# Normalisation, convolution and routed low-rank products on eight cores: order of output products, layout of mean and rstd, order of loads

### What does this kernel compute?

```python
x = u                                             # (2, 8192, 4096), float32
x = x + s4(layernorm(x))                          # causal convolution along the last axis + D * input
x = x + ffn(layernorm(x))
def s4(v):                                        # K: a 4096-tap kernel from a 64-state system
    K = real(ifft(c * (k00 - k01 * k10 / (1 + k11))))
    return irfft(rfft(v, 2 * L) * rfft(K, 2 * L))[..., :L] + D[0] * v
def ffn(xf):                                      # 64 experts, top 16, rank 16
    top_vals, top_idx = top_k(xf @ Wr.T, 16)
    G = scatter(softmax(top_vals))
    h = einsum('nd,krd->nkr', xf, A)
    return einsum('nkr,kdr->nd', h * G[:, :, None], B) * 2.0
```

### Which lines change?

- MR holds mean and then rstd, each contiguous, 256 values. For groups 1 to 7 the spread values are loaded into XC, and one GpSimd copy per group reorders them into MR.
- Five output products instead of four stand ahead of the third convolution (k = 2), and the rest are shifted by one; VectorE and ScalarE follow.
- `tensor_p2` takes in convolutions 14 and 15 and A products 13, 14 and 15 at new places; the turns 0 and 1 come later in it, and turn 2 moves behind the next group's first convolution, with pS in place of pY[0] as its bank.
- The skewed load X2 is issued as soon as its row is there, and the two statistics loads UT follow it. Six of the sixteen At pieces are issued during the squares of setup, and ten behind the skewed load. Bt pieces start one chunk later, and the last eight are issued in group 1.
- VectorE's statistics of group 1 are made at chunks 5 to 12 instead of 0 to 7.

```diff
--- before.py
+++ after.py
@@ -126,7 +126,7 @@
     spst, mrl = sem("spread_store"), sem("spread_load")
     s_v, s_a, s_t = sem("setup_dve"), sem("setup_act"), sem("setup_pe")
     v_c0, g_s0, t_s0, v_mr = sem("cast0"), sem("square0"), sem("sums0"), sem("meanrstd0")
-    a_mr = sem("rstd0")
+    a_mr, g_mr = sem("rstd0"), sem("meanrstd_copied")
     t_w1, t_a1, v_w1, v_a1 = sem("wsum_pe"), sem("asum_pe"), sem("wsum_dve"), sem("asum_dve")
     g_xc, g_xn = sem("centred"), sem("normalised")
     t_st, a_st, t_y, v_x1 = sem("state_pe"), sem("state_act"), sem("conv_pe"), sem("x1_dve")
@@ -179,8 +179,8 @@
 
     NM, VAR, LNV, RR, NR, NB, ZZ, RZ, GS = (m_(2 * i, 2) for i in range(9))
     M8A, M8B = m_(18, 8), m_(26, 8)
-    mean0 = bass.AP(MR, 0, [[512, 128], [1, 2], [4, 128]])
-    rstd0 = bass.AP(MR, 2, [[512, 128], [1, 2], [4, 128]])
+    mean0 = MR.ap()[:, 0:256].rearrange("p (t x) -> p t x", t=2)
+    rstd0 = MR.ap()[:, 256:512].rearrange("p (t x) -> p t x", t=2)
     MV, SPR, VE = m_(34, 4), m_(38, 4), m_(42, 2)
 
     def stat_buf(g, i):
@@ -452,25 +452,28 @@
             if g == 0:
                 for c in range(15):
                     vector_x1(v, 0, c)
-                    if c < 8:
-                        vector_bn(v, 1, 2 * c)
-                        vector_bn(v, 1, 2 * c + 1)
-                    if c == 8:
+                    if 5 <= c < 13:
+                        vector_bn(v, 1, 2 * c - 10)
+                        vector_bn(v, 1, 2 * c - 9)
+                    if c == 13:
                         vector_aggr(v, 1)
             else:
                 vector_x1(v, g, 0)
                 vector_x1(v, g, 1)
-                for j in range(4):
+                for j in range(5):
                     vector_y(v, g - 1, j)
-                    if g < LAST and j != 1:
+                    if g < LAST and j in (0, 2, 3):
                         vector_bn(v, g + 1, (1, None, 2, 3)[j])
-                for k in range(2, 14):
+                for k in range(2, 13):
                     vector_x1(v, g, k)
-                    vector_y(v, g - 1, k + 2)
+                    if g < LAST and k == 2:
+                        vector_bn(v, g + 1, 4)
+                    vector_y(v, g - 1, k + 3)
                     if g < LAST:
-                        vector_bn(v, g + 1, k + 2)
-                    if g < LAST and k == 13:
-                        vector_aggr(v, g + 1)
+                        vector_bn(v, g + 1, k + 3)
+                vector_x1(v, g, 13)
+                if g < LAST:
+                    vector_aggr(v, g + 1)
                 vector_x1(v, g, 14)
             vector_x1(v, g, 15)
             if g == 0:
@@ -591,7 +594,7 @@
         else:
             t.wait_ge(a_st, 15 * (g + 1))
         if c < 2 and g:
-            t.wait_ge(a_ht, 4 * (g - 1) + 3 - c)
+            t.wait_ge(a_ht, 4 * (g - 1) + 1 + c)
         elif n >= 2:
             t.wait_ge(v_x1, n - 1)
         if n == 0:
@@ -613,6 +616,7 @@
             if g:
                 t.wait_ge(v_sc, 2 * g)
                 t.wait_ge(v_he, 4 * (g - 1) + 2)
+                t.wait_ge(a_ht, 4 * (g - 1) + 3)
             else:
                 t.wait_ge(v_w1, 1)
         if g == 0:
@@ -645,10 +649,10 @@
 
     def tensor_turn(t, g, e):
         i = 4 * g + e
-        o = (pY[0], pY[1], pY[0], pT)[e]
+        o = (pY[0], pY[1], pS, pT)[e]
         t.wait_ge(v_he, i + 1)
         if e == 2:
-            t.wait_ge(a_ht, 4 * g + 1)
+            t.wait_ge(v_sc, 2 * (g + 1))
         if e == 3:
             t.wait_ge(a_st, min(15 * (g + 1) + 2, 15 * NG))
         for k in range(4):
@@ -694,6 +698,7 @@
                 t.wait_ge(v_a1, 2)
             else:
                 tensor_conv(t, g, 0)
+                tensor_turn(t, g - 1, 2)
                 tensor_conv(t, g, 1)
                 tensor_turn(t, g - 1, 3)
                 tensor_out(t, g - 1, 0)
@@ -702,12 +707,14 @@
                 tensor_aprod(t, g, 1)
                 tensor_out(t, g - 1, 2)
                 tensor_out(t, g - 1, 3)
-                for k in range(2, 14):
+                tensor_out(t, g - 1, 4)
+                for k in range(2, 13):
                     tensor_conv(t, g, k)
-                    tensor_out(t, g - 1, k + 2)
+                    tensor_out(t, g - 1, k + 3)
                     tensor_aprod(t, g, k)
-                tensor_conv(t, g, 14)
+                tensor_conv(t, g, 13)
             tensor_p2(t, g)
+        tensor_turn(t, LAST, 2)
         tensor_turn(t, LAST, 3)
         for j in range(NC):
             tensor_out(t, LAST, j)
@@ -718,20 +725,24 @@
                 if hf == 0:
                     if db == 0 and g:
                         t.wait_ge(v_y, NC * g - 1)
-                    if db == 1 and g:
-                        tensor_conv(t, g, 15)
-                    if db == 3 and g:
-                        tensor_aprod(t, g, 14)
-                    if db == 11 and g:
-                        tensor_aprod(t, g, 15)
-                    if db == 18:
+                    if g:
+                        if db == 2:
+                            tensor_conv(t, g, 14)
+                        if db == 6:
+                            tensor_aprod(t, g, 13)
+                            tensor_conv(t, g, 15)
+                        if db == 11:
+                            tensor_aprod(t, g, 14)
+                        if db == 17:
+                            tensor_aprod(t, g, 15)
+                    if db == 22:
                         t.wait_ge(v_gt, NGT * g + 3)
                         t.wait_ge(a_st, 15 * (g + 1))
                         for k in range(2):
                             m = t.matmul(pT.ap()[0:1, 128 * k:128 * (k + 1)], nmb.ap()[:, k:k + 1],
                                          identb.ap()[:, :], start=True, stop=True, skip_group_check=True)
                         m.then_inc(t_nm, 1)
-                    if db == 26:
+                    if db == 29:
                         t.wait_ge(a_nm, g + 1)
                         for k in range(2):
                             m = t.matmul(pH[k].ap()[:, :], nmrow.ap()[0:1, 0:128],
@@ -741,12 +752,10 @@
                 else:
                     if db == 0 and g:
                         t.wait_ge(v_y, NC * g)
-                    if db == 14:
+                    if db == 24:
                         tensor_turn(t, g, 0)
-                    if db == 18:
+                    if db == 29:
                         tensor_turn(t, g, 1)
-                    if db == 24:
-                        tensor_turn(t, g, 2)
                 m = t.matmul(pH[2 + hf].ap()[:, :], xbt(db, 1), at(db, hf), start=(db == 0), stop=False,
                              skip_group_check=True)
                 if hf == 1 and db % 2 == 1:
@@ -814,28 +823,33 @@
                 for c in range(15):
                     scalar_st(a, 0, c)
                     scalar_xb(a, 0, c)
-                    if c == 9:
+                    if c == 14:
                         scalar_spread(a, 1)
             else:
                 scalar_st(a, g, 0)
+                scalar_turn(a, g - 1, 2)
                 scalar_st(a, g, 1)
                 scalar_turn(a, g - 1, 3)
                 scalar_xb(a, g, 0)
                 sync_store(a, NC * (g - 1))
                 scalar_xb(a, g, 1)
-                for j in range(1, 4):
+                for j in range(1, 3):
                     sync_store(a, NC * (g - 1) + j)
                 for k in range(2, 15):
                     scalar_st(a, g, k)
+                    if k == 2:
+                        for j in range(3, 5):
+                            sync_store(a, NC * (g - 1) + j)
                     scalar_xb(a, g, k)
-                    if k < 14:
-                        sync_store(a, NC * (g - 1) + k + 2)
+                    if k < 13:
+                        sync_store(a, NC * (g - 1) + k + 3)
                     if g < LAST and k == 14:
                         scalar_spread(a, g + 1)
             scalar_xb(a, g, 15)
             scalar_gate(a, g)
-            for e in range(3):
+            for e in range(2):
                 scalar_turn(a, g, e)
+        scalar_turn(a, LAST, 2)
         scalar_turn(a, LAST, 3)
         for j in range(16):
             sync_store(a, NC * LAST + j)
@@ -849,16 +863,19 @@
                 p.wait_ge(a_mr, 2)
             else:
                 p.wait_ge(mrl, 16 * g)
+                p.tensor_copy(MR.ap().rearrange("p (q x) -> p q x", q=4),
+                              bass.AP(XC, 0, [[512, 128], [1, 4], [4, 128]])).then_inc(g_mr, 1)
+                p.wait_ge(g_mr, g)
         if n:
             p.wait_ge(g_xn, n)
-        m3 = bass.AP(MR, 0, [[512, 128], [0, 2], [1, 2], [4, 128]])
-        r3 = bass.AP(MR, 2, [[512, 128], [0, 2], [1, 2], [4, 128]])
-        x3 = XC.ap().rearrange("p (b t x) -> p b t x", b=2, t=2)
-        p.tensor_tensor(x3, ru(n).rearrange("p (b t x) -> p b t x", b=2, t=2), m3, ALU.subtract).then_inc(g_xc, 1)
```

(37 more changed lines are left out.)

### What did one profiled run look like?

The page is one execution under the profiler, slowest core; times in us unless marked ns, Lnnn a source line. Parts: engine busy times, 40 slices in busy tenths (PEclk is TensorE's granted clock), DMA queues, the critical chain, the costliest instruction groups (busy, mean ns, idle before and its releaser), DMA issues.

```text
span 743.3 us, 16143 instructions; the slowest of 8 cores (732.0 to 743.3 us)
## 1 busy us (share of the span) xinstructions
PE 674.2 (91%) x5531; PEld 461.3 (62%) x5531; DVE 344.4 (46%) x753; ACT 231.9 (31%) x483; POOL 426.2 (57%) x309
## 2 busy tenths in 40 slices
PE   2776898949989999899999999999999998999998
PEld 2753453637737675477747675677657773777477
DVE  5344524335564454555544555455445555333433
ACT  1113441214423343223332343243432342333310
POOL 1848994358733783458742882388446864388000
PEclk9897999979999999999999999999999999999999
DMA  8899999976623765066625663276517651343023
GB/s 241 227 183 192 168 157 139 181 220 199 199 72 101 240 214 144 24 213 222 186 67 163 206 213 101 86 241 208 159 47 225 216 171 29 124 148 128 16 84 144
DMA packets 56384, 117.04 MB, mean 157 GB/s; under 512 B 7152, under 2 KB 7280, under 8 KB 55536
## 3 DMA queue, kind: packets, MB, share of 16 engines
q1 hardware_dynamic: 33120, 65.11, 31.0%
q0 software_dynamic: 4752, 17.32, 14.8%
q10 hardware_dynamic: 18432, 33.56, 12.2%
HBM read 99.66 MB, written 33.57 MB: 179 GB/s over the span
## 4 chain that ended last, share of the span: by engine, by line
PE 67%; DVE 9%; DMA 9%; issue 6%; POOL 5%; ACT 2%; DVEq 0%; SPq 0%; ACTq 0%; POOLq 0%
PE pH L676 24%; PE pH L750 11%; PE pH L624 7%; PE pH L625 6%; DMA SG<-ut_in 4%; DMA y_out<-RU 4%; POOL XC L857 3%; PE pH L499 3%; POOL XB L861 2%; PE pT L586 2%; PE pT L587 1%; DVE RU L351 1%; ACT XB L766 1%; PE pY L600 1%; DMA X<-kpb 1%
## 5 line engine op out<-in xcount | busy, mean ns | idle before, releaser
L857 POOL TENSOR_TENSOR XC<-RU,MR 128x512 f32<-128x512 f32 x128 | 195.6, 1528 | 206.4 <-DMA RU<-u_in 108.3
L676 PE MATMUL pH<-hT,Bt 128*128 128x256 bf16 x2048 | 242.3, 273 | 0.0
L861 POOL TENSOR_TENSOR XB<-XC,MR 128x512 bf16<-128x512 f32 x128 | 195.7, 1529 | 32.2 <-POOL XC L857 20.3
L676 PEld LDWEIGHTS pH<-hT,Bt 128*128 128x128 bf16 x2048 | 198.6, 98 | 24.6 <-issue 1.3
L356 DVE TENSOR_TENSOR RU<-pH,RU 128x512 f32<-128x512 f32 x128 | 88.4, 691 | 138.6 <-PE pH L676 138.5
L351 DVE TENSOR_TENSOR RU<-pY,RU 128x512 f32<-128x512 f32 x128 | 87.6, 688 | 103.4 <-PE pY L606 102.3
L750 PE MATMUL pH<-At,XB 128*128 128x512 bf16 x512 | 124.6, 382 | 1.5 <-DVE A1row L479 1.5
L766 ACT CAST XB<-RU 128x512 bf16<-128x512 f32 x128 | 79.1, 618 | 125.6 <-DVE RU L351 115.0
L624 PE MATMUL pH<-At,XB 128*128 128x512 bf16 x256 | 97.3, 380 | 20.4 <-ACT XB L766 20.2
L761 ACT CAST SS<-pT 128x256 bf16<-128x256 f32 x120 | 44.7, 372 | 196.5 <-PE pT L589 131.0
L625 PE MATMUL pH<-At,XB 128*128 128x512 bf16 x256 | 97.4, 381 | 0.0
(11 more groups left out here) (161 smaller groups left out, 704.0 us busy)
## 6 DMA issues: line engine op xcount, KB each, us to landing
y_out<-RU ACTq DMA_DIRECT2D x128, 256.0 KB, 3.5
RU<-u_in SPq DMA_DIRECT2D x112, 256.0 KB, 3.6
SG<-ut_in SPq DMA_DIRECT2D x96, 256.0 KB, 4.1
At<-at_in POOLq DMA_DIRECT2D x16, 512.0 KB, 43.3
Bt<-bt_in POOLq DMA_DIRECT2D x16, 512.0 KB, 34.4
RU<-u_in SPq DMA_DIRECT2D x4, 1024.0 KB, 12.4
UT<-ut_in SPq DMA_DIRECT2D x2, 2048.0 KB, 17.3
MR<-spd SPq DMA_DIRECT2D x7, 256.0 KB, 4.8
```

Of the source, the lines that this page charges most:

```text
L676: m = t.matmul(o[:, b * 256:(b + 1) * 256], Bt.ap()[:, j * 2048 + kb * 256 + b * 128:j * 2048 + kb * 256 + (b + 1) * 128], hT.ap()[:, kb * ...
L857: p.tensor_tensor(x3, ru(n).rearrange("p (b t x) -> p b t x", b=2, t=2), m3, ALU.subtract).then_inc(g_xc, 1)
L861: p.tensor_tensor(xb(c).rearrange("p (b t x) -> p b t x", b=2, t=2), x3, r3, ALU.mult).then_inc(g_xn, 1)
```

### How long did it take before?

| | |
|---|---|
| time, median of 2 | 751.04 us (749.38 to 752.7) |
| time of the profiled execution | 744.8 us |
| its span, slowest core (core 1) | 743.3 us |
| spans of the eight cores | 732.0 to 743.3 us |
| mean granted TensorE clock of core 1 | 0.979 |
| TensorE busy | 674.2 us, 91% |
| TensorE weight loads | 461.3 us, 62% |
| VectorE busy | 344.4 us, 46% |
| ScalarE busy | 231.9 us, 31% |
| GpSimd busy | 426.2 us, 57% |
| moved by DMA | 117.04 MB, mean 157 GB/s |

### What was expected?

The prediction took TensorE to bound the steady passes (81 to 84 of 86 us) and a serial start the first 120 us. Its terms, 6 + 4 + 12 = 22 us, took 751 to 729 us, range 714 to 744.

### Faster or slower?

The edit cost 0.87% of the run time.

| | before | after |
|---|---|---|
| time, median | 747.61 us (22 runs) | 754.88 us (23 runs) |
| ratio after to before | | 1.0087, 95% interval 1.0058 to 1.0115 |
| profiled execution, time | 744.8 us | 753.07 us |
| its span, slowest core | 743.3 us (core 1) | 751.5 us (core 5) |
| granted clock, median of the cores of each die | 0.982, 0.983 | 0.972, 0.973 |

The changed kernel is slower by 0.9%, about 6.5 us. The forecast was 729 us, counted from the 751 us of the first two runs.

What follows compares the result with a forecast made beforehand.

Steps and rivals of the forecast that it cites:

- The skewed load saves 6 us: In the serial start, X2's load from kpb, issued ahead of 4 MB of statistics rows, sheds some 6 of 9.28 us.
- Contiguous mean and rstd bring 4 us: GpSimd's centring and scaling steps, 1.53 us each, get shorter with contiguous operands; counted as 7 us, 4 in expectation.
- The weave hides 12 us over seven passes: Output product ahead of convolution 2, spread products and later turns hide 1.5 to 2 us of TensorE's waits a pass.
- The late A pieces leave room for 10 us: Ten A pieces, issued some 20 us later, end at about 104 us; the first product pass ends near 117.
- The strongest way to the other side: A pieces land behind statistics rows, output weights late: first two passes stall 20 us, steady passes return 6; 765 us.

### Why was the prediction wrong?

The prediction was 729 us, 22 us less than the 751 us of the first runs; the kernel became 0.9% slower (ratio 1.0087, interval 1.0058 to 1.0115).

The main cause of the outcome is the new order of loads and statistics. It lets the weights land late and makes mean and rstd of group 1 late, and the time comes back as waits of TensorE in group 1. With the whole old order of loads and statistics put back, and the contiguous mean and rstd and the new weave kept, the kernel took 0.9938 of the time before (0.9913 to 0.9964), and the stretch from the mean row of group 0 to that of group 1 (a mean row is a small product that TensorE makes once per group) fell from 105.3 to 92.9 us (90.6 before the change). Two things make the loss together:

- The weights come late. The statistics rows and ten of sixteen A pieces both wait for the skewed load, the DMA engines fall to a share of 0.72 at 40 to 60 us, and the last output weight lands at 189 us in place of 153. With the rows' load alone back in its place the share is 1.03 and the stretch 100.2 us; with the A pieces alone back, 1.05 and 101.4 us.
- Mean and rstd come late. The statistics of group 1 are made at chunks 5 to 12, and their spread leaves at 104.8 us, when the convolutions of group 0 are done. GpSimd waits 24.9 us for it. With rows, statistics and spread all back, and the weights late (179 us), the stretch is 94.7 us. With the weights back (154 us) and mean and rstd late (129 us) it is 94.4 us. So either repair is enough; both together are not the sum.

Of the nine kernels, the four in which TensorE idled for 18 to 22 us in that stretch are those in which mean and rstd were back at 123 us or later and the last output weight landed at 169 us or later. In the other five, with only one of the two or neither, it idled 7 to 14 us. The gaps of the DMA engines do not sort them so well. With the last eight output weights alone issued ahead of group 1, the share at 120 to 140 us was 0.98 and the stretch still 104.5 us; with rows, statistics and spread back it was 0.66 there and the stretch 94.7 us. Why the two have to meet is not shown by a run of its own.

A further 4.4 us of the stretch of 14.7 us is TensorE being busy longer (83.4 against 79.0 us) with the same number of products. Its granted clock was 0.83 at 120 to 140 us, in which it had waited for the normalised chunk, where before it was 1.00; over the stretch it was 0.90 against 0.94 (means of eight cores). The clock has the two levels 1.2 and 2.4 GHz, and a share between them is a window with both. The lower clock goes with the longer waits; no run takes the two apart.

Point by point:

- *The skewed load saves 6 us.* It landed at 50 us in place of 58, and TensorE's wait for it fell from 8.2 to 3.6 us (means of the cores), 4.6 us. But this was worth nothing at the end of group 0: the mean row came at 115.0 us with the early load and at 115.4 us with the old order of loads. From the landing of the load to the mean row TensorE waited 6.2 us for normalised chunks with the early load and 0.1 us with the late one (means of eight cores). GpSimd could not follow: it was held for 5.35 us after its second chunk by issuing ten A pieces, and its last chunk of group 0 started at 99.7 us against 100.2 with the late load. What failed in this term is that a shorter wait was counted as saved time without asking for the next supplier. The reason given, 4 MB of statistics rows in its way, was not the whole one: with the A pieces in setup and the rows behind it, it still took 8 us. Whichever of the two loads is ahead of it delays it. The fast load and the gap of the DMA engines at 40 to 60 us are the same thing, seen from two sides.
- *Contiguous mean and rstd bring 4 us.* The mechanism was right: a step fell from 1.53 to 1.27 us. Group 0 ended earlier by about 7 us for this alone (122.5 to 115.4 us with the two kernels that differ in it), but this was given back in group 1 (86.2 to 92.9 us), as the transfers ended no earlier.
- *The weave hides 12 us over seven passes.* It hid nothing in the steady passes and brought some 3 us ahead of them: six steady passes took 480.0 us before and 480.4 us after, with TensorE idle for 17.1 us in both. In these six passes the wait for the gated product fell from 2.8 to 0.8 us and the wait for the cast chunk rose from 10.8 to 14.0 us (means of eight cores). With the weave alone the mean row of group 1 came at 208.7 us in place of 211.7, and the time was 0.9969 of before (0.9937 to 1.0001). The term took a sum of waits for a sum that can be removed. It was also read too large: windows of 86 us were taken for passes, while a pass is 80.0 us long, of which TensorE idles 2.9 us and has 2.3 us of these two waits (means of eight cores), not 3.2. That one wait grew as the other was bridged suggests that TensorE runs up to its supplier at the next place; no run shows what limits the supplier.
- *The late A pieces leave room for 10 us.* They landed at 101 us, close to the 104 us of the estimate. The step that failed most stands here: the prediction followed the transfers to the last A piece and stopped. Behind it come the sixteen output weight pieces, as large as the A pieces, the round trip of mean and rstd, and the first output stores and reloads. The last output weight landed at 189 us in place of 153. The estimate had in hand that transfers fill all 16 DMA engines up to 120 us, and it put nothing in the sum for making them later.
- *The statistics of group 1 at later chunks* have no term in the prediction at all. They are the second of the two things above: with rows, statistics and spread back, the stretch fell from 105.3 to 94.7 us, and about half of that, 5.5 us, came with the statistics and spread (the rest with the rows).
- *The strongest way to the other side* came near it: output weights late, a stall in the first two passes. It was priced at 20 us of stall, with 6 us left of the gains; measured were 14.7 us in group 1 against 6.1 us gained ahead of it. That half of the mechanism was seen, but it was not worked into the sum; the late statistics were not seen.

The Trainium skill, DMA: Bandwidth & Descriptors, section "Issuing engines are not separate DMA queues", says that transfers from all issuing engines run on the same 16 DMA engines and interleave. The trace agrees: an output store of 256 KB, 3.5 us in the median, took 11.32 us behind the output weights before, and 11.36 us at 156 us after.

### What carries over to other kernels?

Where the DMA engines are full through the start, follow the whole backlog up to the moment at which it has drained, and not only to the piece that is needed first; here a group 0 that ended 7 us earlier brought the end of group 1 forward by 0.4 us, because the transfers behind it landed no earlier. A small load that is on the critical path gets fast when the DMA engines are empty, and that emptiness has a price: put behind it only what leaves enough to transfer, and check that the engine that has to follow can do so. Two delays can each be harmless and cost time together, so when a change brings both, try each repair alone and both at once. And a small wait at many places of a steady pass is not a saving until the supplier itself is shown to have slack. Measure the length of a pass between two marks of the trace before dividing by it.

### What did the runs show of the hardware that was not expected?

- GpSimd's two-input float32 step of 128x512 took 1528 ns with one operand at a step of 16 bytes and 1269 ns with all contiguous. The bf16 square took 1.04 to 1.14 us; it is of another type and reads one tile twice, and which of the two makes it shorter is not shown. A float32 copy of the same size, which reads one operand at a step of 16 bytes, took 1097 ns.
- Issuing ten A pieces one after another kept GpSimd for 5.35 us, about 0.54 us each, between the second and the third chunk of group 0.
- A store of 2 KB to DRAM (spd<-sml) took 9.63 us while the DMA engines were full; the median of the seven was 2.2 us.
